# Last expert stage: results scattered by token inside the block loop, and read back by plain transfers

## The diff under test

The matrix product that lists the token of each slot now lists the number of the pair plus one, 1 to 8192, and 0 for an empty slot. From it VectorE makes two columns for each block: the token (the pair's number, less 4096 for the second choice) and the destination row (the pair's number, or a row of its own behind the 8192 for an empty slot). In the block loop GpSimd issues, after the fetch of block b, an indirect scatter of the results of block b - 9. Result buffers are six instead of four. When all scatters have landed, SyncE issues 16 plain transfers of 512 rows each (one for each tile and choice, six buffers), and VectorE adds four groups for each transfer.

```diff
-    NIN, NHB, NY, NR = 6, 2, 4, 8
+    NIN, NHB, NY, NR = 6, 2, 6, 6
+    LAG = NIN + 3
...
-    num_i, num = sb("num_i", [P, NG], I32), sb("num", [P, NG])
+    num_i, num = sb("num_i", [P, NJ], I32), sb("num", [P, NJ])
+    dump_i, dump = sb("dump_i", [P, NBLK], I32), sb("dump", [P, NBLK])
+    listed, empty, late_half = (sb(n, [P, NBLK]) for n in ("listed", "empty", "late_half"))
+    dest_u = sb("dest_u", [P, NBLK], U32)
...
-    y_rows = nc.dram_tensor("m3_y_rows", (NBLK * P, D), FP32, kind="Internal").ap()
+    y_rows = nc.dram_tensor("m3_y_rows", (K * T + NBLK * P, D), FP32, kind="Internal").ap()
...
-            nc.vector.tensor_scalar(bhot[j % 4][:], iota[:, 0:NBLK], blk[:, j:j + 1], num[:, j % NG:j % NG + 1], ALU.is_equal, ALU.mult).then_inc(hot_ready, 1)
+            nc.vector.tensor_scalar(bhot[j % 4][:], iota[:, 0:NBLK], blk[:, j:j + 1], num[:, j:j + 1], ALU.is_equal, ALU.mult).then_inc(hot_ready, 1)
...
     def tokens_dve(dve):
         dve.wait_ge(hot_used, NJ)
-        nc.vector.tensor_copy(tok_u[:], TOKEN[:, 0:NBLK]).then_inc(tok_ready, 1)
+        listing.begin(0)
+        nc.vector.tensor_scalar(listed[:], TOKEN[:, 0:NBLK], 1.0, None, ALU.subtract)
+        nc.vector.tensor_scalar(empty[:], TOKEN[:, 0:NBLK], 0.5, None, ALU.is_lt).then_inc(listing.sem, 1)
+        dve.wait_ge(listing.sem, listing.next())
+        nc.vector.tensor_scalar(late_half[:], listed[:], float(T), float(T), ALU.is_ge, ALU.mult).then_inc(listing.sem, 1)
+        dve.wait_ge(listing.sem, listing.next())
+        nc.vector.tensor_tensor(out=late_half[:], in0=empty[:], in1=late_half[:], op=ALU.subtract)
+        nc.vector.tensor_tensor(out=dump[:], in0=empty[:], in1=dump[:], op=ALU.mult).then_inc(listing.sem, 1)
+        dve.wait_ge(listing.sem, listing.next())
+        nc.vector.tensor_tensor(out=tok_u[:], in0=listed[:], in1=late_half[:], op=ALU.add).then_inc(tok_ready, 1)
+        nc.vector.tensor_tensor(out=dest_u[:], in0=listed[:], in1=dump[:], op=ALU.add).then_inc(tok_ready, 1)
...
-        nc.vector.tensor_copy(slot_u[:], slot[:]).then_inc(slot_ready, 1)
...
-    def store_sp(sp, b):
-        sp.wait_ge(y_ready, b + 1)
-        sp.dma_start(y_rows[b * P:(b + 1) * P, :], y[b % NY][:]).then_inc(y_out[b % NY], 16)
-
-    def return_pool(pool, n):
-        g, k = n // K, n % K
+    def scatter_pool(pool, b):
+        pool.wait_ge(y_ready, b + 1)
+        nc.gpsimd.indirect_dma_start(out=y_rows, out_offset=bass.IndirectOffsetOnAxis(ap=dest_u[:, b:b + 1], axis=0),
+                                     in_=y[b % NY][:], in_offset=None).then_inc(y_out[b % NY], 16)
+
+    def return_sp(sp, n):
+        t, k = n // K, n % K
         if n >= NR:
-            pool.wait_ge(added, n - NR + 1)
-        nc.gpsimd.indirect_dma_start(out=back[n % NR][:], out_offset=None, in_=y_rows,
-                                     in_offset=bass.IndirectOffsetOnAxis(ap=slot_u[:, k * NG + g:k * NG + g + 1], axis=0)).then_inc(back_in[n % NR], 16)
+            sp.wait_ge(added, n - NR + 1)
+        sp.dma_start(back[n % NR][:], y_rows[k * T + t * TILE:k * T + (t + 1) * TILE, :].rearrange("(g p) d -> p g d", p=P)).then_inc(back_in[n % NR], 16)
 
     def add_dve(dve, n):
-        g, k = n // K, n % K
+        t, k = n // K, n % K
         dve.wait_ge(back_in[n % NR], 16 * (n // NR + 1))
         if k:
             dve.wait_ge(added, n)
-        nc.vector.scalar_tensor_tensor(out=group_x(g), in0=back[n % NR][:], scalar=w[:, k, g:g + 1], in1=group_x(g),
-                                       op0=ALU.mult, op1=ALU.add).then_inc(added, 1)
+        for i in range(GT):
+            g = t * GT + i
+            s = nc.vector.scalar_tensor_tensor(out=group_x(g), in0=back[n % NR][:, i, :], scalar=w[:, k, g:g + 1], in1=group_x(g),
+                                               op0=ALU.mult, op1=ALU.add)
+        s.then_inc(added, 1)
...
-            for b in range(NBLK):
-                store_sp(sp, b)
+            for i in range(NY):
+                sp.wait_ge(y_out[i], 16 * (-(-(NBLK - i) // NY)))
+            for n in range(NR):
+                return_sp(sp, n)
             for t in range(NT):
-                sp.wait_ge(added, (t + 1) * GT * K)
+                sp.wait_ge(added, (t + 1) * K)
+                for n in range(NR + t * K, min(NR + (t + 1) * K, NT * K)):
+                    return_sp(sp, n)
                 sp.dma_start(args["out"].rearrange("(g p) d -> p g d", p=P)[:, t * GT:(t + 1) * GT, :],
                              x[:, t * GT * D:(t + 1) * GT * D].rearrange("p (g d) -> p g d", d=D)).then_inc(out_done, 16)
...
-            nc.gpsimd.iota(num_i[:], pattern=[[P, NG]], base=0, channel_multiplier=1).then_inc(i_made, 1)
+            nc.gpsimd.iota(num_i[:], pattern=[[P, NJ]], base=1, channel_multiplier=1).then_inc(i_made, 1)
+            nc.gpsimd.iota(dump_i[:], pattern=[[P, NBLK]], base=K * T + 1, channel_multiplier=1).then_inc(i_made, 1)
...
-            pool.wait_ge(tok_ready, 1)
+            pool.wait_ge(tok_ready, 2)
             pool.wait_ge(rows_out, 16 * NT)
-            for b in range(NBLK):
-                fetch_pool(pool, b)
-            pool.wait_ge(slot_ready, 1)
-            for i in range(NY):
-                pool.wait_ge(y_out[i], 16 * (-(-(NBLK - i) // NY)))
-            for n in range(NJ):
-                return_pool(pool, n)
+            for b in range(NBLK + LAG):
+                if b < NBLK:
+                    fetch_pool(pool, b)
+                if b >= LAG:
+                    scatter_pool(pool, b - LAG)
```

More of the change, by code:

```diff
@@ L3889, in routed_stage @@
     slot, blk, off = sb("slot", [P, NJ]), sb("blk", [P, NJ]), sb("off", [P, NJ])
-    slot_u = sb("slot_u", [P, NJ], U32)
     ahot = [sb(f"ahot{i}", [P, P]) for i in range(4)]
@@ L3900, in routed_stage @@
     y = [sb(f"y{i}", [P, D]) for i in range(NY)]
-    back = [sb(f"back{i}", [P, D]) for i in range(NR)]
+    back = [sb(f"back{i}", [P, GT, D]) for i in range(NR)]
     x_rows = nc.dram_tensor("m3_x_rows", (T, D), FP32, kind="Internal").ap()
-    y_rows = nc.dram_tensor("m3_y_rows", (NBLK * P, D), FP32, kind="Internal").ap()
+    y_rows = nc.dram_tensor("m3_y_rows", (K * T + NBLK * P, D), FP32, kind="Internal").ap()
     weights_in, gate_in = sem("weights_in"), sem("gate_in")
@@ L3914, in routed_stage @@
     slots = Chain(sem("slots"), 7)
-    slot_ready, hot_ready, hot_used, tok_ready, ids = (sem(n) for n in ("slot_ready", "hot_ready", "hot_used", "tok_ready", "ids"))
+    listing = Chain(sem("listing"), 4)
+    hot_ready, hot_used, tok_ready, ids = (sem(n) for n in ("hot_ready", "hot_used", "tok_ready", "ids"))
     rows_out = sem("rows_out")
@@ L4302, in _ @@
                     result_dve(dve, b - 3)
-            for n in range(NJ):
+            for n in range(NT * K):
                 add_dve(dve, n)
@@ L4315, in _ @@
             pool.wait_ge(ones_set, 3)
-            pool.wait_ge(i_made, 2)
+            pool.wait_ge(i_made, 3)
             nc.gpsimd.tensor_copy(ones[:], filled[:]).then_inc(consts, 1)
@@ L4323, in _ @@
             nc.gpsimd.tensor_copy(iota_e[:], iota_i[:, 0:E])
+            nc.gpsimd.tensor_copy(dump[:], dump_i[:])
             nc.gpsimd.tensor_copy(num[:], num_i[:]).then_inc(consts, 1)
```

## The program it belongs to

```python
x = x + _L3_ffn_ref(_layernorm(x, axis=-1), gate_w, wg, wu, wd)
# _L3_ffn_ref, xf = its input as (4096, 256):
scores = jax.nn.softmax(xf @ gate_w.T, axis=-1)
topk_w, topk_idx = jax.lax.top_k(scores, K)                  # K = 2
topk_w = topk_w / (jnp.sum(topk_w, axis=-1, keepdims=True) + 1e-20)
combine = jnp.zeros((T, E)).at[jnp.arange(T)[:, None], topk_idx].add(topk_w)
g = jnp.einsum('th,ehi->tei', xf, wg)
u = jnp.einsum('th,ehi->tei', xf, wu)
a = jax.nn.silu(g) * u * combine[:, :, None]
y = jnp.einsum('tei,eih->th', a, wd)
```

## Where the time went without the edit

| What | Value |
|---|---|
| Measured time, median of 3 | 4208.63 us |
| The profiled execution's own time, and its span | 4206.88 us, 4205.1 us |
| TensorE matmul, busy over the span | 3815.4 us (91%) |
| GpSimd, busy over the span | 902.8 us (21%) |
| First fetch of rows of the last stage (timeline): start, duration on GpSimd | 3947.76, 2.18 us |
| Last store of results begins, on the chain of waits | 4112.12 us |
| 4050 to 4100 us: TensorE, VectorE, GpSimd busy | 48.13, 16.24, 21.98 us |
| 4150 to 4205 us: TensorE, VectorE, GpSimd busy | 0.00, 18.40, 34.02 us |
| Granted TensorE clock, 4050 to 4100 us | 1.00 |

### Its profile

How to read it: one execution, slowest core, us unless ns; L and a number is a source line. 1 busy time by engine, 2 the same in 40 slices (tenths; PEclk the granted TensorE clock), 3 DMA queues, 4 the chain that set the end, 5 groups by cost and what they waited for, 6 DMA issues and landing times. The chain is left out here.

```text
span 4205.1 us, 77385 instructions
## 1 busy us (share of the span) xinstructions
PE 3815.4 (91%) x27015; PEld 3261.5 (78%) x27016; DVE 2606.3 (62%) x5925; ACT 1920.1 (46%) x4783; POOL 902.8 (21%) x744
## 2 busy tenths in 40 slices
PE   7877999999999887999999999799989999998790
PEld 5666888888777775888888888688878887777670
DVE  7979999999577545565665565433334334776633
ACT  6766666666323443444444444333333332885140
POOL 1113333333101441000000000133322333011245
PEclk9998999999999998999999999899999999998695
DMA  2010000000002112111111111422232221003144
GB/s 77 19 64 2 1 0 0 0 0 1 20 20 78 51 51 73 47 42 41 40 37 40 42 39 41 117 73 68 70 106 78 73 74 52 16 15 103 56 134 130
DMA packets 150008, 209.39 MB, mean 50 GB/s; under 512 B 21072, under 2 KB 87920, under 8 KB 149488
## 3 DMA queue, kind: packets, MB, share of 16 engines
q1 hardware_dynamic: 142880, 187.16, 14.3%
q0 software_dynamic: 6864, 18.75, 1.6%
HBM read 178.20 MB, written 27.66 MB: 49 GB/s over the span
## 5 line engine op out<-in xcount | busy, mean ns | idle before, releaser
L1606 POOL TENSOR_TENSOR peer_tab<-peer_sims 128x2048 f32<-128x2048 f32 x64 | 247.3, 3884 | 275.8 <-ACT peer_sims L1583 247.5
L1599 ACT ACTIVATE peer_tab<-peer_sims 128x128 f32<-128x128 f32 x1024 | 305.6, 393 | 0.0
L1654 DVE SCALAR_TENSOR_TENSOR peer_tab<-peer_tab,peer_th 128x2048 f32<-128x2048 f32 x128 | 298.3, 2372 | 2.6 <-ACT peer_tab L1599 2.3
L1671 PE MATMUL bank<-ident,peer_tab 128*128 128x128 f32 x2048 | 247.7, 275 | 23.7 <-DVE peer_tab L1654 23.7
L1671 PEld LDWEIGHTS bank<-ident,peer_tab 128*128 128x128 f32 x2048 | 234.5, 142 | 37.1 <-DVE peer_tab L1654 24.6
L1721 PE MATMUL bank<-peer_wd,peer_hh 128*128 128x256 f32 x1024 | 246.4, 384 | 2.5 <-DVE peer_hh L1712 2.4
L1694 PE MATMUL bank<-peer_hT,peer_wg 128*128 128x256 f32 x1024 | 244.3, 382 | 0.0
L981 DVE TENSOR_TENSOR moe2a_b<-moe2a_a,moe2a_spread 128x512 f32<-128x512 f32 x104 | 74.2, 714 | 249.4 <-ACT moe2a_a L955 249.4
L1694 PEld LDWEIGHTS bank<-peer_hT,peer_wg 128*128 128x128 f32 x1024 | 195.8, 191 | 27.1
L981 DVE TENSOR_TENSOR moe2b_b<-moe2b_a,moe2b_spread 128x512 f32<-128x512 f32 x96 | 68.0, 708 | 233.5 <-ACT moe2b_a L955 231.2
L1721 PEld LDWEIGHTS bank<-peer_wd,peer_hh 128*128 128x128 f32 x1024 | 184.8, 190 | 31.1 <-DVE peer_hh L1712 7.5
(11 more groups left out here) (529 smaller groups left out, 10786.8 us busy)
## 6 DMA issues: line engine op xcount, KB each, us to landing
mha_wo<-mha_wo SPq DMA_DIRECT2D x128, 256.0 KB, 2.6
moe2b_spread<-moe_shares SPq DMA_DIRECT2D x48, 256.0 KB, 3.1
moe2a_spread<-moe_shares SPq DMA_DIRECT2D x40, 256.0 KB, 3.2
m_y_rows<-moe_y SPq DMA_DIRECT2D x79, 128.0 KB, 1.7
att_ctxT<-in_ctxT_dram SPq DMA_DIRECT2D x24, 256.0 KB, 2.6
spare<-in_ctxT_dram SPq DMA_DIRECT2D x16, 256.0 KB, 2.6
ffn_in_gq<-in_ctxT_dram SPq DMA_DIRECT2D x16, 256.0 KB, 2.7
ffn_in_gq<-in_ctx_dram SPq DMA_DIRECT2D x16, 256.0 KB, 3.0
```

The costliest lines, as they stand in the source:

```text
L1599: i = nc.scalar.activation(tab[g][h][:, b * P:(b + 1) * P], sims[:, g, 1, h, :], ACT.Identity, bias=sims[:, g, 0, h, b:b + 1])
L1606: nc.gpsimd.tensor_tensor(out=tab[g][h][:].rearrange("p (a b) -> p a b", b=P), in0=sims[:, g, 1, h, :].unsqueeze(1).broadcast_to([P, NB, P ...
L1654: nc.vector.scalar_tensor_tensor(out=tab[g][h][:], in0=tab[g][h][:], scalar=th[:, g, h:h + 1], in1=tab[g][h][:], op0=ALU.is_ge, op1=ALU.mu ...
L1671: i = nc.tensor.matmul(TB[n % 2][:, j * P:(j + 1) * P], tab[g][h][:, blk * P:(blk + 1) * P], core.ident[:], start=(j == 0 and h == 0), sto ...
```

## On the chip

About level: a run takes 0.19% less time than it did.

The changed kernel takes 4202.43 us (median of 19 runs) beside 4211.17 us for the kernel before (19 runs beside them). The ratio is 0.9981, with a 95% interval of 0.9974 to 0.9987: a gain of about 8 us, and of 0.2%. The profiled execution has a span of 4201.0 us against 4205.1.

A forecast was written before the change was run, and what follows sets the result against it. It took GpSimd's issues to bound the loop and transferred bytes the return: return 36 us later, then 36 to 42 us of transfers plus ends, span 4199 against 4205.1, hence 4203 us measured time, range 4191 to 4221.

The forecast's parts named there:

- the loop turns GpSimd bound: Block loop: GpSimd, with two issues per block, needs 2.51 us per block against TensorE's 1.97.
- a scatter costs what a gather costs: Block loop: each scatter takes 1.25 us of GpSimd, like a gather behind the loop, 0.95 us of it work.
- a scatter might take 1.5 us of GpSimd: Block loop: at 1.5 us per scatter the loop grows 20 us, time 4222 us; chance of slower overall 0.24.
- The end of the loop: Block loop: 158 issues end near 4148 us and the last scatter lands near 4151, 2.8 us as for a gather.
- The return: Behind the loop: 12.6 MB at 300 to 353 GB/s, 36 to 42 us, plus 3.5 us before and 8 us after.
- the additions run beside the transfers: Return: VectorE's 64 additions take 31 us beside the 36 us of transfers.
- The steps before the loop: Before the block loop: four extra VectorE steps make the first fetch start about 0.7 us later.
- TensorE is granted its lower clock: Block loop: TensorE, idle in a quarter of it, might get its lower clock; chance of slower overall 0.24.
- a longer front: Up to the return: it begins near 4151 us instead of 4114.7, 36 us later.
- The closing sum of the forecast: Whole change: 79 us saved, nearly paid back by 36 us of loop and 43 us of transfers, gain about 6 us.
- its own positions: Profiled span: return starts near 4151 us, end likeliest 4199 against 4205.1 before, a gain of about 6 us.
- the lower end of 4195 for the span: Profiled span: forecast to end at 4195 to 4204 us, against 4205.1 before.

## Looking back

### Why the prediction was nearly right, and where its terms were off

The main cause of the measured outcome, 8 to 9 us gained of 4211 (ratio 0.9981): the return of the results no longer needs GpSimd and is 49 us shorter, and GpSimd's 79 scatters make the block loop 38 us longer. Each half was run by itself. With the plain return alone the kernel took 4165.62 us against 4213.83, 48 us less; with the scatters alone, and 64 gathers back, it took 4254.77 us, 41 us more.

- **That the loop turns GpSimd bound** was right. The forecast was 2 x 1.25 = 2.51 us per block against TensorE's 1.97; it is 2.57, and GpSimd's busy time rose from 22 to 38 us of 50 with nothing but 0.30 us gaps between issues. When SyncE fetched the rows plainly and only the scatters stayed on GpSimd, the loop fell from 205 to 159 us; with the scatters left out and the rest of the change kept, it took 165. The Trainium skill, page "DMA: Bandwidth & Descriptors", section "SWDGE vs HWDGE vs iDMA", says that plain transfers belong on SyncE or ScalarE and irregular ones on GpSimd. The traces fit this in so far as 16 plain transfers by SyncE took 41 us to the end where 64 gathers by GpSimd took 90; no run here issued plain transfers from GpSimd.
- **That a scatter costs what a gather costs** was nearly right. A gather in the return of the kernel before took 0.949 us and they came 1.254 us apart; in the changed loop fetches take 0.971 us and scatters 0.989, 1.283 us apart. Over 157 intervals that is 4.6 us more. The price doesn't hang on bytes: a scatter of 8 columns took 0.990 us. It isn't simply the turn from one direction to the other: with two fetches and two scatters issued in turn, two blocks took 5.15 us, as with one of each in turn. What it is stays open. The forecast named as a way to lose that a scatter might take 1.5 us of GpSimd; it takes 0.99 and a gap of 0.30.
- **The end of the loop** was forecast 202.5 us behind the first fetch and came after 205.1. The dearer issues are 4.6 us of this; two smaller errors went the other way. The 2.8 us to the landing were added to the end of the last issue, but they run from its start, so about 1.25 us were counted twice; and a scatter lands in 2.4 us.
- **The return** was where the sum went wrong: from the first plain transfer to the end it was taken at about 48 us (3.5 before the first landing, 36 for 12.6 MB, 8 from the last addition to the end), and 41.2 were measured. Each term was nearly right by itself: the first transfer landed after 3.9 us, the DMA engines were busy for 35 us at 360 GB/s, and 8.2 us passed from the start of the last addition to the end. The failed step was to add them, because they overlap. The first landing, 3.9 us, and the last write out, 3.2 us, move bytes that stand in the 12.6 MB already, so that only 29 us lie between the first addition and the last: 3.9 + 29.1 + 8.2 = 41.2. Seen from the bytes, only about 1 us in front of the first and 5 us behind the last come on top of the 35.
- **That the additions run beside the transfers** was right: with half of them left out the return took the same 41.2 us, and VectorE's waiting rose from 10.7 to 23.1 us.
- **The steps before the loop** were taken as four more VectorE steps and 0.7 us. They are six more instructions (seven where there was one), and measured 1.2 us.
- **That TensorE is granted its lower clock** when idle in a quarter of the loop was held open as a way to lose time. It didn't happen: the granted clock is 1.00 from 4000 to 4150 us with TensorE busy 38 to 39 of each 50 us.

In sum the forecast was a longer front by 36 us (39.4 measured, loop and steps together) and a shorter return by 42 (49.2 measured): -6 us against -9.8 in the traces and -8.7 in the medians. The closing sum of the forecast, 79 us saved less 36 and 43, gives nothing and not the 6 us that its own positions give, and the lower end of 4195 for the span doesn't come out of its terms either, which give 4199 to 4205. Two errors of 3 and 7 us partly cancelled, and the kernel before read 4211.17 us beside the changed one, not the 4208.63 that the forecast of 4203 started from; so it is partly luck that 4202.43 lies so close to it.

The same page of the Trainium skill, section "Bandwidth", gives about 358 GB/s as what each of the two cores on one HBM domain gets when both stream, and 425 GB/s for a 16 MB load by one alone. This kernel runs on one core. Its mean, 360 GB/s over 35 us, happens to lie near the first figure, but slices of about 1 us reach 390, so that figure is no ceiling here; the second wasn't reached.

### What to carry to other kernels

An indirect transfer of 128 rows by GpSimd took 1.25 to 1.29 us of that engine's time here, whatever it carried, so count issues per block on GpSimd before moving one into a loop: a block of TensorE took 1.97 us, the fetch left about 0.7 us of it, and the second issue lengthened the loop by 38 us. The plain return was worth 48 us by itself, in a kernel that leaves out putting the rows in order, so that it adds other tokens' rows; the full change has to pay for that order. Scattering only as many blocks as GpSimd has time for wasn't tried. When a stretch is bound by transferred bytes, take the bytes over the measured rate once, and add only what lies before the first byte and behind the last.

### What the runs showed of the hardware that was not expected

The time of an indirect issue doesn't hang on the bytes: 0.990 us for 128 rows of 32 bytes and 0.989 us for 128 rows of 1 KB. The Trainium skill, "DMA: Bandwidth & Descriptors", section "Anatomy of one DMA — SWDGE (gpsimd) path", calls the generation of descriptors a small, variable part of a transfer's fixed cost of about 2 us. Here GpSimd is busy for 0.99 of the 2.4 us from a scatter's issue to its landing. No row shows how much of that is descriptors, but as occupation of the engine it bounds the loop: from the first of 158 issues to the last pass 202.6 us of the 205.1 us loop.

The busy time of an issue grew from 0.947 us (fetches alone in the loop) to 0.971 when scatters stand between them, and the last scatters, with no fetch between them, still took 0.97. The kernel whose scatters had only plain transfers beside them showed 0.959, and there GpSimd mostly waited before each one. None of the runs separates a reason.

The block loop of TensorE also ran faster with plain fetches, 1.88 us per block against 1.97 with gathers, at the same granted clock of 1.00. This wasn't followed up.
